# Splitting the bias rows on GpSimd, its selection matrices written between sums of squares, and 10 buckets counted by ScalarE

### What is the reference?

```python
xn = layernorm(x)
msgs = mlp(xn[dst]);  agg = segment_sum(msgs, src)      # 50,000 edges
gnn = mlp(xn + agg)                                     # mlp(h) = relu(h@w1+b1)@w2+b2
qkv = xn @ Wqkv.T + bqkv                                # 8 heads of 32
qn, kn = q/|q|*(scale*temperature), k/|k|*scale
mix = second-order attention of (qn, kn, v) @ Wproj.T + bproj
x = x + gnn + mix
out = x + layernorm(y + top-2-of-16 expert FFN(y)),  y = layernorm(x)
```

### Which lines change?

1. VectorE's `split_bias` is gone. GpSimd does its six instructions right after `one_rows`, behind a wait for the bias loads, and then clears `selw`.
2. GpSimd's twelve `affine_select` stand one behind each sum of tiles 0 to 11, the copy to `sel` behind the twelfth. The wait for `EXTRA`, and the two instructions that use it, stand behind the sum of tile 12.
3. ScalarE counts in tiles 2 and 3 alone (10 buckets); `root(G, T, 2)` stands in tile 2 ahead of the counts. VectorE writes 10 masks without a count and 15 with one.
4. VectorE waits for `preps` (1) ahead of `neg_slot_r`, since the columns overwrite `selw`, and for `preps` (3) in `norms`.

```diff
-COUNT_TILES = (2, 3, 4)
+COUNT_TILES = (2, 3)
@@ GpSimd
-            chain.add(pool.memset(selw, 0.0))
-            chain.wait()
-            for base, step in ((0, 0), (-1, -1), (31, -1)):
-                for k in range(4):
-                    v = selw[32 * k:32 * k + 32, :].rearrange("p (d i) -> p d i", i=32)
-                    alone(pool.affine_select(out=v, in_=v, compare_op=ALU.not_equal, fill=1.0, base=base,
-                                             pattern=[[step, 16], [-1, 32]], channel_multiplier=1))
-            pool.tensor_copy(sel.rearrange("p a b -> p (a b)"), selw).then_inc(s.preps, 1)
-            pool.wait_ge(s.extra_in, 16 * len(EXTRA))
-
-            pool.tensor_tensor(bsum_bc, bsum_bc, bproj_bc, ALU.add).then_inc(s.preps, 1)
-            pool.tensor_scalar(temp_t, temp_t, SCALE2, None, ALU.mult).then_inc(s.preps, 1)
-
+            pool.wait_ge(s.bias_in, 16 * len(SMALL))
+            rows = bias_bc[0:96, :]
+            alone(pool.tensor_copy(bias_parts, rows))
+            alone(pool.tensor_tensor(rows, rows, bias_parts, ALU.subtract))
+            chain.add(pool.tensor_copy(bias_parts[32:64, :], rows[32:64, :]))
+            alone(pool.tensor_copy(bias_parts[64:96, :], rows[64:96, :]))
+            alone(pool.tensor_tensor(rows[64:96, :], rows[64:96, :], bias_parts[64:96, :], ALU.subtract))
+            pool.tensor_copy(bias_parts[64:96, :], rows[64:96, :]).then_inc(s.bias_split, 1)
+            pool.wait_ge(s.bias_split, 1)
+            alone(pool.memset(selw, 0.0))
+            picks = [(base, step, k) for base, step in ((0, 0), (-1, -1), (31, -1)) for k in range(4)]
@@ GpSimd, the sums
             for t in range(POOL_NORMS):
                 halve(t)
+                if t < len(picks):
+                    base, step, k = picks[t]
+                    pool.wait_ge(s.norm_part, t + 1)
+                    v = selw[32 * k:32 * k + 32, :].rearrange("p (d i) -> p d i", i=32)
+                    alone(pool.affine_select(out=v, in_=v, compare_op=ALU.not_equal, fill=1.0, base=base,
+                                             pattern=[[step, 16], [-1, 32]], channel_multiplier=1))
+                if t == len(picks) - 1:
+                    pool.tensor_copy(sel.rearrange("p a b -> p (a b)"), selw).then_inc(s.preps, 1)
+                    pool.wait_ge(s.preps, 1)
+            pool.wait_ge(s.norm_part, POOL_NORMS)
+            pool.wait_ge(s.extra_in, 16 * len(EXTRA))
+
+            pool.tensor_tensor(bsum_bc, bsum_bc, bproj_bc, ALU.add).then_inc(s.preps, 1)
+            pool.tensor_scalar(temp_t, temp_t, SCALE2, None, ALU.mult).then_inc(s.preps, 1)
@@ ScalarE, the front
                         squares(t - 1)
+                    if at(t, (2,)):
+                        root(G, T, 2)
                     if t in COUNT_TILES:
                         counts(COUNT_TILES.index(t))
-                    if at(t, (3,)):
-                        root(G, T, 2)
@@ VectorE
             normalise(0, 2)
-            split_bias()
             normalise(2, G)
...
+            dve.wait_ge(s.preps, 1)
             dve.tensor_scalar(neg_slot_r, slot_r, -1.0, None, ALU.mult).then_inc(s.sort_key_ok, 1)
...
                 dve.wait_ge(s.norm_root, n)
+                dve.wait_ge(s.preps, 3)
```

More of the change, by code:

```diff
@@ L1203, in normalise @@
                                       ALU.subtract, ALU.mult).then_inc(s.xn_ready, 1)
[L1206 to L1215, removed]
             def encode():
```

### What does the profiler show before the change?

One profiled execution on the slowest core, in us unless ns is written; L12 is line 12 of the kernel. 1 busy time (PEld: TensorE's weight loads), 2 busy tenths in 40 slices (PEclk: granted clock), 3 DMA queues, 4 the chain that ended last, 5 costly groups with the idle time before them and its releaser, 6 DMA issues.

```text
span 1311.2 us, 23874 instructions
## 1 busy us (share of the span) xinstructions
PE 1119.9 (85%) x6748; PEld 798.8 (61%) x6749; DVE 878.8 (67%) x2210; ACT 536.5 (41%) x1432; POOL 846.1 (65%) x917
## 2 busy tenths in 40 slices
PE   5699887889687769999898999978983999999975
PEld 4476553344254446665565566656872999999964
DVE  7499998999966877766676666642447333433368
ACT  3456764688511104444444434412430333233364
POOL 5257776999877777777777777770003455555557
PEclk9699997999888989999999999987985999999988
DMA  6001110000033333333333344455850122222264
GB/s 172 21 24 21 17 14 10 1 7 0 20 105 105 105 102 104 102 104 104 100 104 102 103 132 136 135 95 142 266 186 25 61 70 71 68 72 71 69 163 147
DMA packets 52297, 113.27 MB, mean 86 GB/s; under 512 B 13298, under 2 KB 27224, under 8 KB 52106
## 3 DMA queue, kind: packets, MB, share of 16 engines
q0 software_dynamic: 29072, 74.65, 20.0%
q1 hardware_dynamic: 23162, 37.87, 9.4%
HBM read 94.16 MB, written 18.24 MB: 86 GB/s over the span
## 4 chain that ended last, share of the span: by engine, by line
PE 50%; DVE 8%; DMA 8%; POOL 8%; issue 6%; ACT 3%; DVEq 1%; ACTq 0%; SPq 0%; POOLq 0%
PE bank L1937 11%; PE bank L2200 9%; PE bank L2211 8%; DMA big<-msg_rows,const 7%; POOL big L774 6%; PE bank L2014 3%; PE bank L2006 2%; PE bank L2113 2%; PE bank L2026 2%; PE bank L1882 2%; PE bank L1908 1%; DVE big L1300 1%; PE bank L2189 1%; DVE node_buf L1388 1%; DVE big L1761 1%
## 5 line engine op out<-in xcount | busy, mean ns | idle before, releaser
L774 POOL DMA_INDIRECT big<-msg_rows,const x416 | 405.6, 975 | 126.6 <-issue 83.3
L1937 PE MATMUL bank<-big 128*128 128x256 f32 x832 | 240.0, 414 | 70.5 <-DMA big<-msg_rows,const 56.7
L1388 DVE TENSOR_TENSOR node_buf<-node_buf,bank 125x256 f32 x416 | 173.4, 417 | 163.7 <-PE bank L1937 157.2
L1937 PEld LDWEIGHTS bank<-big 128*128 128x128 f32 x832 | 149.7, 200 | 125.7 <-DVE node_buf L1388 58.8
L1137 ACT ACTIVATE mid<-bank,const 128x128 f32<-128x128 f32 x256 | 73.2, 368 | 193.6 <-PE bank L2200 193.6
L1043 ACT ACTIVATE big<-bank 128x500 f32<-128x500 f32 (+1 forms) x208 | 107.3, 571 | 105.6 <-PE bank L2006 105.6
L1300 DVE TENSOR_SCALAR big<-bank,big 125x416 bf16<-125x416 f16 x330 | 150.3, 481 | 0.0
L812 POOL DMA_INDIRECT moe_rows<-mid,const x64 | 72.3, 1130 | 92.6 <-DVE mid L1714 89.5
L2211 PE MATMUL bank<-big,mid 128*128 x512 | 121.0, 380 | 0.0
L1805 PE MATMUL bank<-big 125*128 125x416 bf16 x330 | 86.2, 349 | 19.4 <-DVE big L1300 9.9
L719 POOL DMA_INDIRECT sort_rows<-big x70 | 83.7, 1195 | 23.3 <-issue 22.3
(11 more groups left out here) (332 smaller groups left out, 2130.3 us busy)
## 6 DMA issues: line engine op xcount, KB each, us to landing
big<-L_ffn_w SPq DMA_DIRECT2D x32, 512.0 KB, 5.3
big<-msg_rows,const POOLq DMA_INDIRECT x416, 2.7
big<-moe_rows SPq DMA_DIRECT2D x10, 560.0 KB
msg_rows<-big SPq DMA_DIRECT2D x25, 125.0 KB
xn_rows<-mid POOLq DMA_DIRECT2D x5, 625.0 KB, 6.0
x_buf<-x SPq DMA_DIRECT2D x5, 560.0 KB
out<-big SPq DMA_DIRECT2D x5, 448.0 KB
node_buf<-L_ffn_b SPq DMA_DIRECT2D x1, 2048.0 KB
```

The costliest lines, as they stand in the source:

```text
L774: pool.indirect_dma_start(msgs[slot], None, msg_rows, bass.IndirectOffsetOnAxis(edge_idx[:, n:n + 1], 0)).then_inc(msgs_in[slot // 2], 16)
L1388: dve.tensor_tensor(rows, rows, agg_ps[2 * half + j][0:P, :], ALU.add).then_inc(s.agg_add, 1)
L1937: mm(agg_ps[k % 4], hot_src[turn][:, k, :], msgs[slot], start=True, stop=True, skip_group_check=True).then_inc(s.agg_mm, 1)
```

### How long did it take before?

| | us |
|---|---|
| median of 3 runs | 1310.19 |
| lowest, highest | 1309.37, 1311.78 |
| the profiled execution | 1314.07 |
| its span, first to last instruction | 1311.2 |
| busy in the span: TensorE, VectorE, GpSimd, ScalarE | 1119.9, 878.8, 846.1, 536.5 |

### What happened to the run time?

The edit saved 0.66% of the run time.

| | before | after |
|---|---|---|
| median of 5 runs, us | 1310.87 | 1302.22 |
| lowest, highest | 1309.37, 1311.91 | 1299.58, 1304.23 |
| the profiled execution, its span | 1314.07, 1311.2 | 1299.58, 1297.9 |
| first scan starts | 63.49 | 50.22 |
| `neg_slot_r` (`sort_key_ok`) starts | 111.87 | 100.33 |

The front's 1310.19 us was the median of the first three of these five runs. The ratio is 0.9934, with an interval of 0.9920 to 0.9948: the change saves 8.65 us (6.8 to 10.5), where I had forecast 12.3. The two profiles differ by 13.3 us of span.

The account below looks back on a forecast made before the run. The first scan at 63.49 us, held by TensorE's late tile 4 and ScalarE's last counts, was taken to set the end. A 13.8 us gain less 1.5 in the scans gave 1310.19 - 12.3 = 1297.9 us, range 1295 to 1303.8.

Parts of the forecast that it names:

- clock rival: Front: TensorE's clock falls in the 2.8 us wait before the transposes, costing 3.4 to 4.5 us; 1301.3 to 1302.4; chance 0.26.
- Part 1, on GpSimd: Front: six bias-row instructions take about 9.2 us and end at 19.2; a delay up to 2.5 us is harmless.
- Part 1, on VectorE: Front: without the bias rows VectorE loses nearly 7.4 us of work, from 11.71 to 19.17 us.
- part 4: Scan stage: selection writes beside VectorE's scans cost 1.5 us, bounds 0 and 7.0; GpSimd's end stays hidden by 1.9 us.
- Part 2: Front: late loads behind the sums; node rows hold the moments until 34.5 us; TensorE goes on at 38.0, not 42.02.
- Part 3: Front: 10 buckets on ScalarE, 15 on VectorE; first scan at 49.7 instead of 63.49 us, a gain of 13.8.
- The sum: Whole kernel: 13.8 - 1.5 = 12.3 us, taken alike from the profiled execution (to 1301.8) and the median (to 1297.9).
- The other rivals: Scans lose 7.0 us to the port lock (0.08); late bias rows lose 3.3 to 8.3 us in the front (0.08).
- slower rival: Scan stage: GpSimd becomes the bound; at 7.5 us for a sum and a write the time is 1314; chance 0.03.

Follow-up runs that it names:

- four lines: The kernel before with only the changed counts (10 buckets on ScalarE, 15 on VectorE) and the root ahead of them in tile 2: 1300.97 us, ratio 0.9932.

### Why was the prediction right, and which terms were mis-sized?

The direction, the place and the range hold: 1302.22 us lies within 1295.0 to 1303.8, and `sort_key_ok` sets what follows. The size was off: 8.65 us for 12.3, and 1297.9 lies below all five runs (1299.58 to 1304.23). The range held because it took in the rivals: 1302.22 lies within the clock rival's 1301.3 to 1302.4, while in the profile beside it the clock held. So part of the hit is luck.

- **Part 1, on GpSimd: right.** The bias rows had landed by 9.1 us (9 taken). The six instructions ran 8.8 us (9.2 forecast), 1.03 us a cast (the last one 1.26) and 1.99 to 2.12 a subtraction (1.05 and 2.24), and ended at 17.95 instead of 19.2. TensorE waited 1.23 us for them. In the other two profiles of after it didn't wait for them, as its first matmul came at 12.30 and 12.89 us instead of 10.66.
- **Part 1, on VectorE: wrong.** I counted 7.4 us as freed. VectorE reached its masks 3.0 us sooner, and with the bias rows back on it 3.2 us sooner. The term that I left out is what GpSimd's long instructions do to the normalised rows: 1.8 us of work took 6.67. I had priced that sharing on GpSimd's side alone ("plus 1 us for VectorE in the way"). The rule that I cited from the Trainium skill (SBUF — State Buffer, § Who interferes with whom: the later one of the two fully blocks) would have given it; here the rows agree, with normalised tiles of up to 2.15 us beside a subtraction of 2.12. For the scans of part 4 they don't show a full block: 1.73 us lost, of the 7.0 that it would cost at most.
- **Part 2: right in time, half right in reason.** Moments ended at 34.4 (34.5), root at 34.73 (34.5 to 34.8), TensorE went on at 38.18 (38.0). But I saw VectorE well ahead and the node rows as what holds it; it waited only 0.46 us, and issued all at once they gained nothing. One wrong term (7.4 us) was covered by a bound that nearly coincided, which is luck.
- **Part 3: right but for one term.** Counts ended at 41.6 (41.85), transposes at 42.65 (42.8) after a wait of 2.34 (2.8), sums over counts at 46.81 (47.1), first scan 50.22 (49.7). From the sums to the first scan I took 2.6 us at the full clock, and it was 3.41. The fourth profile of before, at the full clock, has 2.74. The difference is in the two short steps at 48.25 us: 0.63 and 0.51 us instead of 0.21 and 0.18, beside GpSimd's sum of squares, which in the kernel after runs from 48.06 us. I had priced GpSimd's work beside the scans alone.
- **Part 4: right.** The stage costs 1.73 us more (1.5, of 0 to 7.0); without the writes in it, 48.36 to 48.39 again. The copy ended at 94.2 us, 6 us ahead of `neg_slot_r`. The memset behind the scatters starts 12.3 us sooner than in the earlier trace rows, after a wait of 6.93 us.
- **The sum: this is the step that failed.** "The gain is taken from each alike" set the front of one execution as that of the median. For the pair of profiles the sum was 12.3 and the gain at `sort_key_ok` 11.54 us (13.27 at the first scan). But the 13.8 us of the first scan held the half clock of the earlier trace rows, and I took that as certain. Over four profiles of before the first scan is at 62.07 us on average, over three of after at 50.81: 11.3 us. Less 1.9 for the stage (50.13 against 48.27 on average), 9.4 us reach `sort_key_ok`, and the medians' 8.65 (6.8 to 10.5) agree with that. The agreement is no proof, though: four and three profiles, perhaps with a share of the chip in them, whose spans still differ by 11.4 us on average (1310.9 and 1299.5). A hint stood in the table: the profiled execution was 3.9 us above the median. I noted it and went on.
- **The clock rival, at 0.26,** isn't one case or the other for this kernel: after the wait ahead of the transposes the clock held in the first two profiles of after (2.34 and 1.74 us) and fell in the third (2.48 us). It cost 1.7 us there (sums 2.1 us later, 0.4 of it VectorE's), not 3.4 to 4.5, since it rose again within tile 4. What share of the timed executions have it, the profiles can't tell.
- **The other rivals** didn't come: the scans lost 1.73, not 7.0; the bias rows weren't late; `neg_slot_r` didn't wait for GpSimd. (In the slower rival 7.5 us for a sum and a write gives 1314.9 us, not 1314.)

From `sort_key_ok` to the end it was 1199.3, 1201.4, 1202.5 and 1199.0 us in the profiles of before and 1197.6, 1197.6 and 1200.5 in those of after. So the stages behind the sort spread by some 3 us in either kernel. That the first two of after lie lowest adds to the 13.3 us of the pair; whether the change has a part in it stays open. The kernel with node rows at once, which holds the whole change, took 1202.3 us there, so the change doesn't keep them short. Open too is whether the kernel with the writes beside the moments is really faster: its profile says 1.8 us at `sort_key_ok`, and no median here resolves that.

### What carries over to other kernels?

Before work is moved from VectorE to GpSimd, look at what VectorE will run beside it: here float32 `tensor_scalar` was stretched up to the length of GpSimd's instructions (2.15 us beside 2.12), a subtraction from 1.22 to 1.60 us and the f16 masks from 1.82 to 4.19 by selection writes, and the engine that was to be freed wasn't, while moments and accumulating counts left room for GpSimd's work. Read several profiled executions before a half-rate stretch of TensorE's clock goes into a sum, and set the profiled time against the median: here they differed by 3.9 us, a third of the expected gain, and the profiled front was one of the slower ones. And try the smallest part of a change alone; here four lines carried it.

### What did the runs show of the hardware that I had not expected?

- Five `tensor_scalar` of 125x256 in float32 take 1.8 us on VectorE alone and 6.67 us beside GpSimd's casts and subtractions of 1024 columns, whose subtractions took 1.99 and 2.12 us there (no run has them alone).
- Short steps are hit too: a scan and a subtraction of 25 columns took 0.63 and 0.51 us beside GpSimd's sum, 0.21 and 0.18 without it.
- The same selection write takes 0.708 to 0.717 us beside `bn_stats` and accumulating counts, and 0.709 to 1.306 beside scans; the scans' median goes from 1.059 to 1.265 us.
- After the same wait of 2.48 us ahead of the transposes TensorE's clock held in two kernels (writes beside the moments, node rows at once) and fell in two (bias rows back on VectorE, the third profile of after). In the wait ahead of it, for relu of tile 3, TensorE had been idle for 0.72 and 1.05 us where the clock held and for 1.10 and 1.54 where it fell. Four cases, two of them 0.05 us apart, don't show that this decides it.
- In different profiles of one program the clock falls in different waits. A half-rate tile 0 cost the kernel before nothing, since TensorE waited later on anyway, and in both profiles that had it the clock held through the wait for relu of tile 3, where it fell in the other two.
